# The empty slot beside the first expert, the column sums one expert later, the last two tiles stored singly

**Profiler page.** One profiled execution on the slowest core, in us unless ns is written; L12 is line 12 of the kernel. 1 busy time (PEld: TensorE's weight loads), 2 busy tenths in 40 slices (PEclk: granted clock), 3 DMA queues, 4 the chain that ended last, 5 costly groups with the idle time before them and its releaser, 6 DMA issues.

```text
span 160.2 us, 3089 instructions
## 1 busy us (share of the span) xinstructions
PE 148.7 (93%) x985; PEld 130.9 (82%) x985; DVE 109.3 (68%) x326; ACT 74.7 (47%) x226; POOL 93.5 (58%) x123
## 2 busy tenths in 40 slices
PE   7989869999999999999999999999999999999950
PEld 5567649999896888988889988897899887989940
DVE  0898999678867556878688777954887142493870
ACT  3043546685568976658277554372342254400000
POOL 8668789571437927848855996646535343212460
PEclk9999999999999999999999999999999999999995
DMA  5999989992003567566577656669572113329787
GB/s 143 315 362 348 471 324 354 343 298 30 2 8 104 140 232 170 176 130 123 165 207 169 136 150 154 175 168 220 85 170 22 23 24 33 33 33 275 250 277 250
DMA packets 25524, 28.40 MB, mean 177 GB/s; under 512 B 4259, under 2 KB 24580, under 8 KB 25477
## 3 DMA queue, kind: packets, MB, share of 16 engines
q1 hardware_dynamic: 21058, 22.76, 44.7%
q0 software_dynamic: 3072, 4.33, 16.4%
q10 hardware_dynamic: 1378, 1.12, 2.2%
HBM read 21.51 MB, written 8.79 MB: 189 GB/s over the span
## 4 chain that ended last, share of the span: by engine, by line
PE 35%; DMA 34%; DVE 11%; issue 7%; POOL 4%; ACT 4%; SPq 1%; POOLq 1%; ACTq 0%
DMA ysum<-eo,idx 26%; PE bank L245 8%; PE bank L246 7%; PE bank L247 7%; PE bank L1182 6%; DMA x_all<-ysum 5%; DVE st L665 3%; PE bank L1193 2%; DMA xg<-rows,idx 2%; PE bank L1192 2%; POOL xn_all L463 1%; PE bank L1171 1%; DMA rows<-wd 1%; PE bank L1039 1%; DVE home_b L761 1%
## 5 line engine op out<-in xcount | busy, mean ns | idle before, releaser
L433 POOL DMA_INDIRECT ysum<-eo,idx x16 | 29.8, 1865 | 31.3 <-DMA ysum<-eo,idx 21.2
L245 PE MATMUL bank<-wkvr_s,xt_all 128*128 128x256 f32 (+1 forms) x96 | 29.2, 304 | 2.4 <-DVE xt_all L695 0.9
L246 PE MATMUL bank<-wkvr_s,xt_all 128*128 128x256 f32 (+1 forms) x96 | 27.1, 283 | 0.0
L247 PE MATMUL bank<-wkvr_s,xt_all 128*128 128x256 f32 (+1 forms) x96 | 27.1, 282 | 0.0
L425 POOL DMA_INDIRECT xg<-rows,idx x16 | 19.4, 1211 | 7.7 <-issue 4.3
L1182 PE MATMUL bank<-xgt,wgu 128*128 128x128 f32 (+1 forms) x192 | 23.9, 274 | 0.0
L1182 PEld LDWEIGHTS bank<-xgt,wgu 128*128 128x128 f32 (+1 forms) x192 | 22.5, 187 | 0.2
L245 PEld LDWEIGHTS bank<-wkvr_s,xt_all 128*128 128x128 f32 x96 | 18.1, 188 | 4.3 <-DVE xt_all L695 1.9
L245 PE MATMUL bank<-xt_all,sw_s 128*128 128x512 f32 (+1 forms) x48 | 20.8, 433 | 0.0
L246 PE MATMUL bank<-xt_all,sw_s 128*128 128x512 f32 (+1 forms) x48 | 18.9, 395 | 0.0
L247 PE MATMUL bank<-xt_all,sw_s 128*128 128x512 f32 (+1 forms) x48 | 18.9, 394 | 0.0
(11 more groups left out here) (165 smaller groups left out, 341.6 us busy)
## 6 DMA issues: line engine op xcount, KB each, us to landing
wgu<-in_w_gu SPq DMA_DIRECT2D x16, 368.0 KB, 3.2
rows<-xn_all SPq DMA_DIRECT2D x4, 512.0 KB, 7.7
wdn<-in_w_dn SPq DMA_DIRECT2D x16, 128.0 KB, 3.2
x_all<-ysum SPq DMA_DIRECT2D x4, 512.0 KB, 5.6
x_all<-in_x SPq DMA_DIRECT2D x3, 512.0 KB, 7.7
trg<-in_trig SPq DMA_DIRECT2D x1, 1024.0 KB, 6.7
out<-xn_all ACTq DMA_DIRECT2D x4, 256.0 KB, 3.1
out<-xn_all SPq DMA_DIRECT2D x4, 256.0 KB, 3.0
```

The costliest lines, as they stand in the source:

```text
L245: nc.tensor.matmul(dst, lt_hi, r_hi, start=start, stop=False)
L246: nc.tensor.matmul(dst, lt_hi, r_lo, start=False, stop=False)
L247: return nc.tensor.matmul(dst, lt_lo, r_hi, start=False, stop=stop)
L433: nc.gpsimd.indirect_dma_start(out=ysum, out_offset=bass.IndirectOffsetOnAxis(ap=idx[:, e:e + 1], axis=0), in_=eo[:, e % G, :], in_offset= ...
```

**Timings so far.**

| | before |
|---|---|
| time, median of 3 | 162.78 us |
| the profiled execution's own time | 162.04 us |
| its span in the profile | 160.2 us |
| TensorE busy, whole span | 148.7 us (93%) |
| TensorE busy from 49 to 100 us | 50.39 of 51.00 us |
| TensorE busy from 100 to 144 us | 43.49 of 44.00 us |
| VectorE, ScalarE, GpSimd busy | 109.3, 74.7, 93.5 us |
| chain that ended last: scatters into `ysum` | 26% of the span |
| chain that ended last: read-back of `ysum` | 8.44 us, from 144.77 us |
| store of two tiles (256 KB), issue to landing | 3.1 us (ScalarE's queue), 3.0 us (SyncE's) |

**Task.**

```python
x = layernorm(x)
# attention block
Xn = layernorm(x) * gamma + beta
Q, K, V = split(Xn @ W_in + b_in)
K, V = rotary(K), rotary(V)
A = 0.5 * sum_over_tokens(K/|K| * V/|V|) + 0.5        # one row of 256 for each sequence
attn = (A * Q) @ W_out + b_out + x
# expert block
scores = softmax(x @ gate_w.T); top 4 of 16 experts, weights normalised
for each expert e: the first 128 tokens that chose it are gathered (xg)
    eout = (silu(xg @ w_gate[e]) * (xg @ w_up[e])) @ w_down[e] * weight
    y[token] += eout
shared = silu(x @ sw_gate) * (x @ sw_up) @ sw_down    # every token, 352 hidden columns
out = x + attn + y + shared
```

**Change tried.** The empty slot moves from the eleventh expert to the first, so the pieces of slots 0 to 9 each come one slot later. The sums of the first sequence are still put together on VectorE behind expert 8, but the column sums on TensorE, and what hangs on them, come beside expert 10, not 9. As the tenth slot's piece now uses the bank into which the first mixing product goes, that product waits for it. The last two tiles are stored one by one.

```diff
--- before.py
+++ after.py
@@ -45,13 +45,14 @@
 
 
 
-FILL = (("S", 0, 2), ("D", 0, 0), ("D", 0, 1), ("S", 1, 0), ("S", 1, 1), ("S", 1, 2), ("D", 1, 0), ("D", 1, 1),
-        ("S", 2, 0), ("S", 2, 1), None, ("S", 2, 2), ("D", 2, 0), ("D", 2, 1), ("S", 3, 0), ("S", 3, 1),
+FILL = (None, ("S", 0, 2), ("D", 0, 0), ("D", 0, 1), ("S", 1, 0), ("S", 1, 1), ("S", 1, 2), ("D", 1, 0), ("D", 1, 1),
+        ("S", 2, 0), ("S", 2, 1), ("S", 2, 2), ("D", 2, 0), ("D", 2, 1), ("S", 3, 0), ("S", 3, 1),
         ("S", 3, 2), ("D", 3, 0), ("D", 3, 1))
 
 KEYS = ((), (0,), (1, 2), (3, 4), (5,), (6,), (7,), (8, 9), (10, 11), (12,), (13,), (14,), (15,), (), (), ())
 
-SUMS = {9: 0, 14: 1}
+TOGETHER = {8: 0, 13: 1}
+SUMS = {10: 0, 14: 1}
 
 M_BANK = (7, 4)
 
@@ -321,8 +322,8 @@
                 else:
                     sp.wait_ge(ot_pool, t + 2)
                 sp.dma_start(out_v[:, t:t + 2, :], sh[:, t:t + 2, :]).then_inc(out_sent[t // 2], 16)
-            for sent in out_sent:
-                sp.wait_ge(sent, 16)
+            for k, sent in enumerate(out_sent):
+                sp.wait_ge(sent, 32 if k == 2 * GROUPS - 1 else 16)
 
         @block.gpsimd
         def _(pool):
@@ -650,9 +651,12 @@
             shared(11, unit_bank(E))
             mix_hi(1)
             shared_hi(11)
-            for t in range(2 * G, TILES, 2):
+            for t in range(2 * G, TILES - 2, 2):
                 act.wait_ge(half_done, t + 2)
                 act.dma_start(out_v[:, t:t + 2, :], sh[:, t:t + 2, :]).then_inc(out_sent[t // 2], 16)
+            for t in (TILES - 2, TILES - 1):
+                act.wait_ge(half_done, t + 1)
+                act.dma_start(out_v[:, t, :], sh[:, t, :]).then_inc(out_sent[-1], 16)
 
         @block.vector
         def _(dve):
@@ -965,8 +969,8 @@
                     accumulate(i)
                 for i in KEYS[e]:
                     rotate(i)
-                if e + 1 in SUMS:
-                    together(SUMS[e + 1])
+                if e in TOGETHER:
+                    together(TOGETHER[e])
 
             shared_mid(10, unit_bank(E - 1))
             shared_lo(10)
@@ -1264,6 +1268,7 @@
                     unit(e)
                 if e == 11:
 
+                    pe.wait_ge(sm_done, 8)
                     mixing(0, 0)
                     mixing(0, 1)
             unit(16)
```

**Effect.** The edit cost 2.2% of the run time.

| | before | after |
|---|---|---|
| time, median of 10 | 162.61 us | 167.06 us |
| lowest to highest | 162.11 to 165.22 us | 165.32 to 168.98 us |
| ratio to before | | 1.0223 (95% interval 1.0171 to 1.0276) |
| span of the profiled execution | 160.2 us | 165.7 us |
| TensorE busy | 148.7 us | 149.4 us |

The kernel is 2.2% slower. TensorE's path, which ends in the last mix, now ends 5 us behind the path of the scatters, where before it ended 0.8 us ahead of it. The ratio leaves out the slowest execution of before and the two slowest of after, which count as a slower state of the chip and which the medians above keep. The profiled execution of after took 167.51 us. Lines of after stand 1 to 4 numbers later in the code.

The account below looks back on a forecast made before the run. Two nearly level paths bound it: the scatter chain and TensorE. The last mix, 1.4 us later, ends 0.6 us behind the last addition; less 0.3 us of store, the sum is 0.3 us slower: likeliest 163.1 us, range 161.9 to 164.5.

Parts of the forecast that it names:

- The wait at the first expert: Second expert's transposes end at 54.51 us, ScalarE copies them at 56.29 us behind its squares; TensorE idles some 2.2 us.
- Its end moves by 1.4 us: TensorE's end: 2.2 us new idle less about 0.8 us old (0.36, 0.22, 0.2 us); last mix at about 156.55 us.
- The first scatter leaves some 0.5 us earlier: Scatter chain: ScalarE has one piece less to serve, the second scatter is hardly earlier; the chain was given 0.2 us.
- The last tile alone gives back perhaps 0.3 us: End of kernel: the last tile's store is half the size, giving back perhaps 0.3 us of 3.1 us.
- The column sums one expert later: TensorE at the first column sums: old idle of 0.22 us goes, counted within the about 0.8 us of old idle.

**Why the prediction was wrong.**

**Main cause.** The empty slot was taken from the place where it covered a wait and put where it opened one. TensorE, busy almost without a gap in the kernel before, got two new waits: 2.29 us behind the first expert, for a copy by ScalarE, and 2.34 us ahead of the first mixing product, with 1.53 us of slow products behind the first. In the profiles the last mix, which waits for TensorE's last products, ended 5.60 us later (160.75 for 155.15 us). With the slot alone put back, the kernel took 1.0064 times the kernel before (162.7 for 161.78 us), where the whole change had given 1.0223 times. With ScalarE's squares moved behind the copy and GpSimd's last token weights made one expert earlier, and the slot left where the change put it, the last mix ended at 154.80 us and the span was 159.8 us, beside 160.2 us of the kernel before. Its four executions took 161.57 to 163.87 us; the kernel before took 162.29 to 167.94 us beside them, so that this last comparison rests on the traces.

**The wait at the first expert: right.** It was read from before that the second expert's transposes end at 54.51 us and are copied only at 56.29 us, with squares ahead on ScalarE, and that without the shared piece TensorE would stand for 2.2 us. It stood for 2.29 us. With the squares moved it stood for 0.56 us.

**"Its end moves by 1.4 us": the step that failed.** The sum had the new idle time less about 0.8 us of old waits. Those old waits did go, but they were 0.59 us on TensorE's products (0.15, 0.22 and 0.22 us): the 0.36 us in the sum had been idle time of the weight loads, of which the products felt 0.15 us. Two larger terms were missing.

The first is the second wait, 2.34 us. The prediction took the moved pieces of the shared expert as mere work that comes later, and did not ask what each meets in its new slot. The row was in the trace of before: VectorE stood 3.34 us for GpSimd's token weights, up to 110.33 us, and it stood in the empty slot, where no piece needed it and the scaled copies were already made. After the change a piece did need it, and the copies came an expert later, behind that piece on ScalarE; VectorE stood 4.80 us. With the weights made one expert earlier and nothing else changed, this wait was gone, and the kernel took 164.7 us, 1.0166 times the kernel before, where the change had given 1.0223 times. With the column sums put back instead the wait went too, but TensorE waited 0.9 us for their input, and the time (165.58 us) showed no gain that four executions could resolve.

The second is what idle time does to the products behind it. The prediction priced idle time at its own length. In the profile after, the granted clock of TensorE was 1.00 ahead of the 2.29 us and 0.58 in the 3.76 us behind them; the twelve products of gate and up took 2.77 us, not 1.49. The Trainium skill, "TensorE: Matmul & The Clock Gate", Part 1, says that the clock has two levels, 1.2 and 2.4 GHz, set by how busy the engine was; these rows agree, with 2.77 to 1.49 being a factor of 1.86, though the 2.34 us of idle time further on left the clock at 1.00. The slow stretch does not come every time: the kernel with the sums put back had the same 2.29 us and 1.49 us behind them. The spans of twelve executions of the kernel after fall into groups that differ by about this price: 163.5 to 164.0 us at a mean granted clock of 0.991 to 0.994 (four), 165.0 to 165.7 us at 0.979 to 0.984 (six), and 166.7 and 167.1 us at 0.971 and 0.970. That the slow stretch makes the first two groups is argued from this, not shown: the mean does not say where the clock fell, and in the profile before it was 0.989 with no slow stretch among the experts, only 0.79 from 152 us on, where TensorE ran out of work.

**"The first scatter leaves some 0.5 us earlier": right at the full clock, not in the profile after.** There it left 1.23 us later, as the down product stood behind the slow products. In the kernel with the sums put back, whose profile had no slow stretch, it left at 60.34 us, 0.42 us earlier than before. In the kernel after it did not matter: GpSimd's last addition ended at 155.80 us, 0.14 us earlier than before, and the path behind the scatters was no longer the one that ends last. That path stays close, though: with the token weights made earlier the last addition ended at 158.81 us, behind the last mix at 157.89 us.

**"The last tile alone gives back perhaps 0.3 us": wrong in sign by the traces.** In the kernel after a store of one tile took about 1.25 us to issue and one of two tiles 0.4 us, so the last one started 1.05 us behind the last mix and landed 4.4 us behind it; before, the last pair landed 3.9 us behind the last mix. That is a cost of some 0.5 us. It hides in the spans, which end 4.95 us (after) and 5.05 us (before) behind the last mix, since before the last store to land was the one behind GpSimd's last addition. So the 5.5 us of span are 5.60 us of the last mix and 0.5 us of the store, less 0.6 us that the last mix had to spare before. No run puts the stores back alone.

**The column sums one expert later** were given a gain of 0.22 us and no price. With the slot put back and the rest of the change kept, the kernel took 162.7 us beside 161.78 us, 1.0064 times, with a new wait of 1.5 us for VectorE to read the sums out. There the last mix ended 0.63 us later than before, and the single store behind it landed last. So the other parts of the change cost 0.9 us when the slot is where it was; how much of it is the sums and how much the stores, no run divides.

**What to carry to other kernels.**

Work that is moved on the busiest engine takes with it what it asks of the others. For each piece, look at what the helping engines stand for in its new slot, above all where one of them stands idle in the trace for an engine that isn't on the path: an empty slot at that place may be the cheapest place for it. Idle time opened on TensorE can cost more than its length, here 1.5 us on top of 2.3 us, and not in every execution, so a kernel with such a gap may also spread more. A gain read from the end of the span has to be counted from the work that set that end: here the last mix set it after the change, and GpSimd's last addition before.

**What the hardware showed that was not expected.**

An idle time of 2.29 us was followed by 3.76 us at a mean granted clock of 0.58 in the kernel after and by 3.90 us at 0.56 with the token weights made earlier (the twelve products: 2.77 and 2.76 us), and by full speed (1.49 us) with the column sums put back. What divides them, the runs do not show. The idle time of 2.34 us further on in the kernel after was followed by a stretch at 1.00: from 116.5 us on TensorE's granted clock is 1.00 in the row below (columns as above), with the wait itself in the row ahead of it. A store of one tile (128 KB) took 0.65 to 1.30 us to issue on ScalarE's queue in the profiles, one of two tiles (256 KB) 0.38 to 0.47 us.

```profile
112.00:116.50 4.50, 2.16 (x10) 1.29 (x9) 3.32 (x9) 2.33 (x7) 3.68 (x3) 1.00 0.70 165
116.50:144.00 27.50, 27.50 (x171) 24.40 (x172) 14.07 (x33) 10.14 (x26) 9.35 (x6) 1.00 0.34 55
```
